# An adapter by its own columns and rows, loaded by 4 transfers a pair, and a second stage written out

## The chip, the cores and the metric
The kernel runs on one core of one Trainium2 chip. The time is the device time of one execution in microseconds; the time before is the median of three runs. Work is spread over TensorE (PE; its weight loads are shown as PEld), VectorE (DVE), ScalarE (ACT), GpSimd (POOL) and SyncE (SP), which here only issues transfers. The transfers of all engines run on the same 16 DMA engines.

## What is computed
`x` is 64 sequences of 64 tokens of 512 features. Four layers are added to it one after the other, each on the sum so far:

```python
x = x + L0(x)   # per sequence a 64x64 matrix, picked out of 200, on the token axis
x = x + L1(x)   # attention, 8 heads on 4 key groups, window of 256 keys, paged key/value pool
x = x + L2(x)   # per sequence one of 16 experts: a 512x512 matrix and a bias
x = x + L3(x)   # x @ W.T plus an adapter, per sequence one of 8
# L3, the adapter:
xa    = einsum('btd,brd->btr', x, A[adapter_idx])     # A: 8 x 16 x 512
delta = einsum('btr,bor->bto', xa, Bm[adapter_idx])   # Bm: 8 x 512 x 16
H + delta * scalings[adapter_idx][:, None, None]
```

All of it is float32.

## The kernel before
Two sequences make a pair: 128 rows, one partition each; there are 32 pairs. The first stage (to about 290 us) computes L0 and the projections of L1 pair by pair and writes `x1`, the queries and the new keys and values to DRAM. The second stage, `bodies` with `body(pr, attention, dense, adapted)` on each engine, does the rest. In body p the engines work on three pairs at once: the attention of pair p, the output projection and the expert of q = p - 1, and L3 of r = p - 2. The first four and the last four bodies are written out; between them a loop runs over two bodies at a time. Each engine works its own list in order; the engines are tied by semaphores alone.

Exact float32 products are made of three matmuls (`exact_products`, line 93): high by high, high by low, low by high, where the high part is a rounded copy in float32r and the low part what is left. Ordinary float32 matmuls (`values` line 1481, `expert` line 1506, `scores` line 1460) are used elsewhere.

L3 of pair r: `turn_x(XB3, ...)` turns x on TensorE into bank 7; ScalarE copies the high part to `XTH3` (line 1284), VectorE subtracts for the low part `XTL3` (line 1371). `dense3_high` (line 1552) multiplies the high part by both parts of `W`. `adapter` (line 1514) multiplies all 8 adapters' 128 columns of `A` (4 blocks of 128 features, three products each, 12 matmuls of 128 columns). VectorE takes the result times `adapt`, a table that is zero except for the rows of the pair's own adapters (`XAM`, line 1380), and splits it (`XAH`, `XAL`). `adapted_sum` (line 1519) multiplies by all rows of `B`: 3 matmuls of 512 columns into bank 6, where L3's dense part also stands. `out_sum` (line 1358) adds x, and SP stores the result.

Order on TensorE in a body (line 1562): scores 0, turn x, `turn(q, 6)` and `turn(q, 7)`, keys, `dense3_high`, `adapter`, `values(before, 3)`, scores 1, `turn(p, 0)` and `turn(p, 1)`, keys, `dense3_low`, `adapted_sum`, `output(q, 0, KC)` (12 matmuls), `values`, and then three more rounds of the like with `expert` among them. On ScalarE a body begins with the copy to `XTH3`, then `probs(q, 6)`, `probs(q, 7)`, `keys`, two `exp`. On VectorE `norm(p, 0)` (line 1340) follows those two exponentials, and `turn(p, 0)` waits for it.

Order on SP in a body (line 1204): queries `QB` and window masks `FM` of the next pair, `XB1`, the bias rows `BB`, `weights(0)`, the store of pair r, `weights(1)`. `weights(b)` (line 1213) loads 1 MB of expert matrix, `W` in the profile, after `landed(b)` (line 1207): it waits until the old rows of keys and values of a pair ahead have been gathered. GpSimd gathers them: `held(b)` (line 1147) issues three gathers from the pool after TensorE has used the buffer's last contents (`s_pv`), `fresh(b)` (line 1157) waits for each to land and then issues three gathers of new rows into the same buffers (lines 1152 and 1162 in the profile). Per body: held(0), fresh(0), held(1), fresh(1).

In the first stage the late weights (`Wo`, `W`, `A`, `B`) are loaded and split between the pairs: `late_high` on ScalarE, `late_low` on VectorE (line 627), in five pieces of 1024 columns, the last two after the last pair. The second stage begins when all are split (`first_stage_done`, line 1103).

## Time and profile before

| | us |
|---|---|
| median of three runs (1035.61 to 1037.2) | 1035.92 |
| the profiled execution | 1039.95 |
| its span, first to last instruction | 1038.1 |
| TensorE busy | 999.5 |
| VectorE busy | 660.5 |
| GpSimd busy | 542.8 |
| ScalarE busy | 537.7 |

The page gives busy times and shares, the views behind it the order of time on one engine and the busy time of a stretch. A row of the order of time has its start, its length, engine, line, operation, what it writes and reads, how many instructions stand together, and in brackets how long the engine had been idle before it and what released it. A float32 matmul stands there as two records. `SPq` is the queue of transfers that SP issues: the length of such a row is the issuing, not the transfer.

### The profile page before, as it was taken

What the parts mean: (1) busy time and instruction counts of PE and PEld (TensorE: products, weight loads), DVE (VectorE), ACT (ScalarE), POOL (GpSimd) and SP (SyncE); (2) the same over time, 40 slices, a digit from 0 to 9 for tenths busy, and PEclk for the clock granted to TensorE, in tenths of its full rate; (3) what the DMA queues carried; (4) which work ended last, traced back from release to release, by engine and by line L of the source; (5) the groups of instructions that cost most, each with busy time, mean ns of one, the idle gap of its engine ahead of it and who ended that gap; (6) DMA issues with size and microseconds to landing.
All of it is one profiled execution on the core that took longest, in us unless ns stands there. A gap on an engine that the chain in (4) does not pass through costs nothing.

```text
span 1038.1 us, 24050 instructions
## 1 busy us (share of the span) xinstructions
PE 999.5 (96%) x6438; PEld 714.4 (69%) x6438; DVE 660.5 (64%) x1928; ACT 537.7 (52%) x1337; POOL 542.8 (52%) x597
## 2 busy tenths in 40 slices
PE   8998999999768999999999999999999999999998
PEld 6676777767635777766777766677766677777666
DVE  5897898666744656556656556655655665565562
ACT  4347776667444544455445455554545545544551
POOL 3553644446675555556555555656645555555500
PEclk9999999999969999999999999999999999999999
DMA  4333453365447767777677777767777776777650
GB/s 142 115 126 125 137 171 126 104 201 190 148 123 224 211 194 240 229 205 245 205 215 228 219 202 224 219 196 232 223 213 197 233 210 205 216 237 205 201 201 21
DMA packets 95338, 196.17 MB, mean 189 GB/s; under 512 B 31346, under 2 KB 40114, under 8 KB 87110
## 3 DMA queue, kind: packets, MB, share of 16 engines
q1 hardware_dynamic: 63942, 149.49, 45.8%
q0 software_dynamic: 30784, 44.16, 15.5%
q10 hardware_dynamic: 576, 2.10, 0.6%
q8 instruction: 15, 0.25, 0.1%
q14 instruction: 21, 0.17, 0.1%
HBM read 195.08 MB, written 33.56 MB: 220 GB/s over the span
## 4 chain that ended last, share of the span: by engine, by line
PE 68%; issue 1%; POOL 1%; DMA 1%; DVE 0%; ACT 0%; POOLq 0%; SPq 0%; DVEq 0%; ACTq 0%
PE bank L93 15%; PE bank L1506 12%; PE bank L1460 9%; PE bank L1481 9%; PE bank L1468 8%; PE bank L1556 6%; PE bank L1436 4%; PE bank L1447 3%; PE bank L1560 3%; DMA W<-in_w 1%; POOL KV L1152 0%; DMA KVE<-in_pool,idxs_e 0%; POOL KVE L1162 0%; POOL KV L1162 0%; PE bank L1527 0%
## 5 line engine op out<-in xcount | busy, mean ns | idle before, releaser
L1266 ACT ACTIVATE PR<-SM,nb 128x336 f32<-128x336 f32 x256 | 147.5, 585 | 6.5 <-DVE nb L1338 6.3
L1162 POOL DMA_INDIRECT KV<-kv_scratch,idxs x96 | 96.6, 1007 | 101.0 <-DMA KV<-in_pool,idxs 77.0
L1162 POOL DMA_INDIRECT KVE<-kv_scratch,idxs_e x93 | 93.4, 1004 | 95.6 <-DMA KVE<-in_pool,idxs_e 71.0
L1257 ACT ACTIVATE PT<-bank 112x384 f32<-112x384 f32 x256 | 111.4, 489 | 56.1 <-PE bank L1468 55.1
L1506 PE MATMUL bank<-W,XT 128*64 128x512 f32 x512 | 126.2, 609 | 3.7 <-DMA W<-in_w 3.7
L1152 POOL DMA_INDIRECT KV<-in_pool,idxs x96 | 98.8, 1029 | 49.2 <-issue 24.8
L1152 POOL DMA_INDIRECT KVE<-in_pool,idxs_e x90 | 92.9, 1032 | 54.5 <-issue 30.0
L93 PE MATMUL bank<-wqh,XTH 128*128 128x512 f32 x256 | 106.5, 416 | 9.0 <-DVE XTL L506 6.0
L1468 PE MATMUL bank<-ident,PR 128*112 128x128 f32 x768 | 108.8, 278 | 2.6 <-DVE PR L1345 2.6
L1468 PEld LDWEIGHTS bank<-ident,PR 128*112 128x112 f32 x768 | 83.5, 134 | 34.4 <-DVE PR L1345 19.8
L93 PE MATMUL bank<-wql,XTH 128*128 128x512 f32 x256 | 101.8, 398 | 0.0
L93 PE MATMUL bank<-wqh,XTL 128*128 128x512 f32 x256 | 101.5, 397 | 0.0
L1345 DVE TENSOR_SCALAR PR<-PR,rinv 128x336 f32<-128x336 f32 x256 | 94.7, 411 | 4.5
L795 POOL TENSOR_TENSOR RT<-RT,SW 128x384 f32<-128x384 f32 x31 | 31.4, 1014 | 124.3 <-DVE SW L515 124.3
L1257 ACT ACTIVATE XT<-bank 128x512 f32<-128x512 f32 x32 | 19.1, 598 | 142.8 <-PE bank L1436 142.8
L1334 DVE CUSTOM_DVE_ANT_0 SM<-bank,early 128x336 f32<-128x336 f32 x128 | 64.9, 507 | 34.5 <-PE bank L1460 21.2
L1334 DVE CUSTOM_DVE_ANT_0 SM<-bank,FM 128x336 f32<-128x336 f32 x128 | 64.8, 506 | 27.9 <-PE bank L1460 16.8
L1342 DVE RECIPROCAL rinv<-rs 128x2 f32<-128x2 f32 x128 | 20.6, 161 | 88.9 <-ACT PR L1266 88.9
L1257 ACT ACTIVATE OTH<-bank 128x256 fp32r<-128x256 f32 x64 | 24.5, 384 | 93.3 <-PE bank L1481 93.3
L93 PEld LDWEIGHTS bank<-wqh,XTH 128*128 128x128 f32 x256 | 48.9, 191 | 26.1 <-DVE XTL L506 13.3
L1506 PEld LDWEIGHTS bank<-W,XT 128*64 128x64 f32 x512 | 31.5, 136 | 51.3 <-issue 39.2
L1328 DVE TENSOR_TENSOR OTL<-bank,OTH 128x256 fp32r<-128x256 f32 x64 | 27.2, 424 | 59.7 <-ACT OTH L1257 59.5
(204 smaller groups left out, 2338.0 us busy)
## 6 DMA issues: line engine op xcount, KB each, us to landing
W<-in_w SPq DMA_DIRECT2D x64, 1024.0 KB, 5.6
X<-in_x SPq DMA_DIRECT2D x32, 256.0 KB, 2.9
x_scratch<-X SPq DMA_DIRECT2D x32, 256.0 KB, 2.0
qt_scratch<-QT SPq DMA_DIRECT2D x32, 256.0 KB, 2.9
XB<-x_scratch SPq DMA_DIRECT2D x32, 256.0 KB
BB<-in_b SPq DMA_DIRECT2D x64, 128.0 KB
out_dram<-XO SPq DMA_DIRECT2D x32, 256.0 KB
kv_scratch<-KVR SPq DMA_DIRECT2D x31, 256.0 KB, 3.1
```

The lines of the kernel that those rows point to most:

```text
L93: last = mm(out, l, r, start=start and i == 0, stop=stop and i == len(todo) - 1)
L1152: pool.indirect_dma_start(out=KV[k][:, c, :], out_offset=None, in_=t["pool"], in_offset=bass.IndirectOffsetOnAxis(ap=idxs[k][:, c:c + 1], ...
L1162: pool.indirect_dma_start(out=KV[k][:, c, :], out_offset=None, in_=kv_d, in_offset=bass.IndirectOffsetOnAxis(ap=idxs[k][:, NCH + c:NCH + c ...
L1257: return nc.scalar.activation(dst, src, ACT.Copy)
L1266: nc.scalar.activation(PR[u % 2][:, :], SM[u % 2][:, :], ACT.Exp, bias=nb[:, u:u + 1], scale=SCALE, accum_out=rs[:, u:u + 1]).then_inc(s_e, 1)
L1334: v.tensor_tensor_reduce(out=SM[u % 2][:, :], in0=bank[u % 2][:, 0:SPAN], in1=FM[k][:, :], scale=1.0, scalar=-3e38, op0=ALU.add, op1=ALU.m ...
L1345: v.tensor_scalar(PR[g2][:, :], PR[g2][:, :], rinv[:, 2 * j + g2:2 * j + g2 + 1], None, ALU.mult).then_inc(s_pn, 1)
L1460: mm(bank[g2][:, 0:SPAN], QB[pr.par][rows, b, 2 * gp:2 * gp + 2, :].rearrange("p c t -> p (c t)"), KT[b][rows, gp, :], start=True, stop=Tr ...
L1468: last = nc.tensor.transpose(bank[2 + u % 2][0:CH, c * P:(c + 1) * P], PR[u % 2][:, c * CH:(c + 1) * CH], ident[:, :])
L1481: last = mm(bank[5][g2 * HD:(g2 + 1) * HD, gp * P:(gp + 1) * P], KV[2 * pr.par + b][:, c, (G + g) * HD:(G + g + 1) * HD], PT[g2][:, c, :], ...
L1506: last = mm(bank[6][half * T:(half + 1) * T, :], XT2[:, k, half, :], W2[pr.par][half][:, k * D:(k + 1) * D], start=(k == 0), stop=(k == KC ...
L1556: mm(bank[6][:, :], XTH3[:, k, :], w[:, k, :], start=k == 0 and w is w3_h, stop=False)
```

## The change
The adapter no longer multiplies by all 8 adapters and masks. For each sequence of the pair SP loads its own adapter's columns of `A` and its own rows of `B`.

- In the first stage `A` is kept on the chip in `AS`, each adapter's 16 columns repeated four times (64 columns), in float32. `B`, scaled by `scal`, is split; high part and low part are written to DRAM twice each (`bs_d`, 64 rows for each adapter: high, high, low, low).
- In the second stage SP issues four transfers a body, `adapter_columns(p - 1)`, behind `weights(0)` and the store and ahead of `weights(1)`: `AG` (two of 128 KB, from `AS`) and `BG` (two of 128 KB, from `bs_d`). They wait for the pair before to be done with the buffers (`s_xa`, `s_l3`).
- ScalarE makes, besides the high part, an exact copy of the turned x, `XT3`. VectorE takes the low part from it. The adapter waits for it and for `AG`.
- `adapter` becomes 8 float32 matmuls of 64 columns by 64 rows' results (each sequence with its own columns). The result stands four times on the partitions; VectorE puts the high part and the low part where the rows of `BG` need them (`XA`), and `adapted_sum` becomes one matmul of 512 columns. It moves behind the first half of `output`.
- `bodies` of the second stage is written out for all 34 bodies.
- In the first stage `adapt`, its load and one of the five pieces of late weights go; `scale_b`, `adapter_high`, `adapter_low` and four stores (`store_b`) come in.

```diff
+        AS = sb("AS", [P, NA * KC, 4, RANK])
+                def scale_b():
+                    dve.wait_ge(s_wlate, 16 * 6)
+                    v.tensor_scalar(b_raw, b_raw, scal[:, 0:1], None, ALU.mult).then_inc(s_bsc, 1)
+
+                def adapter_low():
+                    dve.wait_ge(s_wlh, 3)
+                    split(BSH, BSL, b_raw).then_inc(s_wl, 1)
-                between.update({27: late_low(0), 28: late_low(1), 29: late_low(2),
-                                31: in_turn(late_low(3), late_low(4))})
+                between.update({27: late_low(0), 28: late_low(1), 29: adapter_low, 30: late_low(2), 31: late_low(3)})
+                def store_b():
+                    sp.wait_ge(s_wl, 3)
+                    for g in range(4):
+                        sp.dma_start(bs_d[:, g], (BSH, BSL)[g // 2].bitcast(F32)).then_inc(s_bso, 16)
+                def adapter_high():
+                    act.wait_ge(s_bsc, 1)
+                    copy(AS[:, :, :, :], a_raw.rearrange("p (e r) -> p e r", r=RANK).unsqueeze(2).to_broadcast(
+                        [P, NA * KC, 4, RANK]))
+                    copy(BSH, b_raw).then_inc(s_wlh, 1)
...
             def bodies(eng, body):
-                for n in range(4):
-                    body(Pair(n // 2, n % 2), True, n >= 1, n >= 2)
-                with eng.Fori(2, PAIRS // 2 - 1) as i:
-                    body(Pair(i, 0), True, True, True)
-                    body(Pair(i, 1), True, True, True)
-                for n in range(PAIRS - 2, PAIRS + 2):
-                    body(Pair(n // 2, n % 2), n < PAIRS, n <= PAIRS, True)
+                for n in range(PAIRS + 2):
+                    body(Pair(n // 2, n % 2), n < PAIRS, 1 <= n <= PAIRS, n >= 2)
...
+                    def adapter_columns(q):
+                        numbers = [sp.value_load(aid[0:1, bass.ds(q * 2 + b, 1)], min_val=0, max_val=NA - 1)
+                                   for b in range(2)]
+                        wait(sp, s_xa, q)
+                        for b, e in enumerate(numbers):
+                            sp.dma_start(AG[:, b, :], AS[:, :, :, :].rearrange("p (e k) s r -> p e (k s r)", e=NA)
+                                         [:, bass.ds(e, 1)].rearrange("p o c -> p (o c)")).then_inc(s_ag, 16)
+                        wait(sp, s_l3, q)
+                        for b, e in enumerate(numbers):
+                            sp.dma_start(BG[b * T:(b + 1) * T, :].bitcast(F32), bs_d[bass.ds(e, 1)]
+                                         .rearrange("o g r n -> (o g r) n")).then_inc(s_bg, 16)
...
                     if adapted:
                         store(pr.move(-2))
+                    if dense:
+                        adapter_columns(p - 1)
                     if not attention:
                         return
                     weights(1)
...
                         copy(XTH3[:, :, :].rearrange("p k t -> p (k t)"), bank[7][:, :]).then_inc(s_xt3h, 1)
+                        copy(XT3[:, :, :].rearrange("p k t -> p (k t)"), bank[7][:, :]).then_inc(s_xt3f, 1)
...
-                        v.tensor_tensor(XAM[:, :, :], bank[1 if last_dense(p) else 7][:, 0:P].rearrange("p (b t) -> p b t", b=2),
-                                        adapt[:, bass.ds(r * 2, 2)].unsqueeze(2).to_broadcast([P, 2, T]),
-                                        ALU.mult).then_inc(s_xam, 1)
-                        xam = XAM[:, :, :].rearrange("p b t -> p (b t)")
+                        xa = bank[1 if last_dense(p) else 7][:, 0:T]
+                        v.tensor_copy(XAH[:, :], xa).then_inc(s_xah, 1)
+                        v.tensor_scalar(XAM[:, :], xa, sel[:, 1:2], None, ALU.mult).then_inc(s_xam, 1)
+                        dve.wait_ge(s_xah, at(r, 1, 0))
                         dve.wait_ge(s_xam, at(r, 1, 0))
-                        v.tensor_copy(XAH[:, :], xam).then_inc(s_xah, 1)
-                        dve.wait_ge(s_xah, at(r, 1, 0))
-                        low(XAL[:, :], xam, XAH[:, :]).then_inc(s_xal, 1)
+                        wait(dve, s_l3, r)
+                        for b in range(2):
+                            rows = slice(b * T, (b + 1) * T)
+                            v.scalar_tensor_tensor(XA[rows, rows], XAH[rows, :].bitcast(F32), sel[rows, 0:1],
+                                                   XAM[rows, :], ALU.mult, ALU.add).then_inc(s_xal, 1)
...
                 def adapter(r, of):
-                    pe.wait_ge(s_xt3, at(r, 1, 0))
-                    exact_products(mm, bank[of][:, 0:P], [(a_h[:, k, :], a_l[:, k, :], *x3t[k]) for k in range(KC)],
-                                   True, True).then_inc(s_xa, 1)
+                    pe.wait_ge(s_xt3f, at(r, 1, 0))
+                    pe.wait_ge(s_ag, at(r, 32, 31))
+                    for k in range(KC):
+                        for b in range(2):
+                            rows = slice(b * T, (b + 1) * T)
+                            last = mm(bank[of][rows, 0:T], AG[:, b, k * T:(k + 1) * T], XT3[:, k, rows],
+                                      start=k == 0, stop=k == KC - 1, skip_group_check=True)
+                    last.then_inc(s_xa, 1)
 
                 def adapted_sum(r, of):
-                    pe.wait_ge(s_xal, at(r, 1, 0))
-                    exact_products(mm, bank[of][:, :], [(XAH[:, :], XAL[:, :], b_h[:, 0, :], b_l[:, 0, :])],
-                                   False, True).then_inc(s_l3, 1)
+                    pe.wait_ge(s_xal, at(r, 2, 1))
+                    pe.wait_ge(s_bg, at(r, 32, 31))
+                    mm(bank[of][:, :], XA[:, :], BG[:, :], start=False, stop=True).then_inc(s_l3, 1)
...
                     if adapted:
-                        dense3_low()
+                        dense3_low(r)
+                    if dense:
+                        if adapted:
+                            pe.wait_ge(s_xah, at(r, 1, 0))
+                            pe.wait_ge(s_xam, at(r, 1, 0))
+                        output(q, 0, 2)
+                    if adapted:
                         adapted_sum(r, 6)
                     if dense:
-                        if adapted:
-                            pe.wait_ge(s_xam, at(r, 1, 0))
-                        output(q, 0, KC)
+                        output(q, 2, KC)
```

## Rows read from the trace of the kernel before

**Rows 1.** The page: busy time (share) and instructions of TensorE; the loads of `W`.
```profile
PE 999.5 (96%) x6438; PEld 714.4 (69%) x6438; DVE 660.5 (64%) x1928; ACT 537.7 (52%) x1337; POOL 542.8 (52%) x597
...
W<-in_w SPq DMA_DIRECT2D x64, 1024.0 KB, 5.6
```

**Rows 2.** Busy time by stretch; columns: stretch, length, engines, clock, DMA share, GB/s.
```profile
345.00:1010.00 665.00, 665.00 (x4805) 468.20 (x4805) 398.55 (x1354) 333.92 (x943) 362.19 (x399) 1.00 0.73 217
```

**Rows 3.** TensorE in order of time, one pair (body of an even pair).
```profile
608.34 0.48 PE L1556 MATMUL bank<-wlh,XTH 128*128 128x512 f32 x1
...
610.28 0.22 PE L93 MATMUL bank<-XTH,wlh 128*128 128x128 f32 x1
...
611.66 0.88 PE L1481 MATMUL bank<-PT,KV 112*64 112x128 f32 x12
612.47 0.84 PE L1460 MATMUL bank<-KT,early 64*128 64x336 f32 x4
...
615.18 0.39 PE L93 MATMUL bank<-wlh,XAH 128*128 128x512 f32 x1
...
615.88 0.40 PE L93 MATMUL bank<-wlh,OTH 128*128 128x512 f32 x1
...
621.87 1.94 PE L1506 MATMUL bank<-W,XT 128*64 128x512 f32 x8
623.64 0.83 PE L1481 MATMUL bank<-PT,KVE 112*64 112x128 f32 x12
...
630.90 0.48 PE L1556 MATMUL bank<-wlh,XTH 128*128 128x512 f32 x1
```

**Rows 4.** The transfers that SP issues, in order of time, early and in the middle.
```profile
354.91 0.35 SPq L1217 DMA_DIRECT2D W<-in_w  x1
...
486.90 0.34 SPq L1217 DMA_DIRECT2D W<-in_w  x1
...
615.63 1.28 SPq L1225 DMA_DIRECT2D BB<-in_b  x2
621.34 0.34 SPq L1217 DMA_DIRECT2D W<-in_w  x1
621.97 0.36 SPq L1193 DMA_DIRECT2D out_dram<-XO  x1
631.82 0.34 SPq L1217 DMA_DIRECT2D W<-in_w  x1
```

**Rows 5.** Busy time by stretch: between loads of `W`, and two dense microseconds.
```profile
399.60:409.70 10.10, 10.10 (x82) 7.52 (x82) 6.38 (x22) 5.26 (x16) 5.39 (x7) 1.00 0.67 210
409.70:422.50 12.80, 12.80 (x88) 8.68 (x89) 7.48 (x26) 6.09 (x17) 6.81 (x8) 1.00 0.80 225
624.00:625.00 1.00, 1.00 (x14) 0.52 (x9) 0.78 (x4) 0.38 (x1) 0.00 (x0) 1.00 0.99 401
638.00:639.00 1.00, 1.00 (x6) 0.81 (x5) 0.75 (x4) 0.79 (x4) 0.70 (x2) 1.00 0.96 299
```

**Rows 6.** GpSimd in order of time: a pair's first gather, early and in the middle.
```profile
402.94 0.99 POOL L1152 DMA_INDIRECT KVE<-in_pool,idxs_e  x1 [0.31 <-issue]
...
625.48 1.36 POOL L1152 DMA_INDIRECT KVE<-in_pool,idxs_e  x1 [1.58 <-PE bank L1481]
```

**Rows 7.** TensorE in order of time, two bodies that are written out.
```profile
969.14 0.48 PE L1556 MATMUL bank<-wlh,XTH 128*128 128x512 f32 x1
...
991.70 0.48 PE L1556 MATMUL bank<-wlh,XTH 128*128 128x512 f32 x1
```

**Rows 8.** ScalarE, VectorE and TensorE in order of time, between `XTH3` and `turn(p, 0)`.
```profile
607.66 0.60 ACT L1257 ACTIVATE XTH<-bank 128x512 fp32r<-128x512 f32 x1 [2.06 <-PE bank L1436]
...
610.71 0.70 DVE L1345 TENSOR_SCALAR PR<-PR,rinv 128x336 f32<-128x336 f32 x2
...
613.23 0.87 PE L1468 MATMUL bank<-ident,PR 128*112 128x128 f32 x6
```

**Rows 9.** VectorE in order of time, at the switch of stages.
```profile
286.85 2.35 DVE L590 TENSOR_TENSOR wll<-wlr,wlh 128x1024 fp32r<-128x1024 f32 x2
```

More of the change, by code:

```diff
@@ L129, in build @@
         eid = sb("eid", [1, NB], I32)
-        adapt = sb("adapt", [P, NB])
+        aid = sb("aid", [1, NB], I32)
+        sel = sb("sel", [P, 2])
         KVE = sb("KVE", [CH, 2 * NCH * KVW])
@@ L137, in build @@
         FM_e = [early[:, D + i * SPAN:D + (i + 1) * SPAN] for i in range(2)]
-        NWL = KC * D * 2 + KC * P + D
+        NWL = KC * D * 2
+        NWR = NWL + KC * P + D
         wlh = sb("wlh", [P, NWL], F32R)
         wll = sb("wll", [P, NWL], F32R)
+        AS = sb("AS", [P, NA * KC, 4, RANK])
         def late(tile, which):
-            a, n = {"wo": (0, D), "w3": (KC * D, D), "a": (2 * KC * D, P), "b": (2 * KC * D + KC * P, D)}[which]
-            k = 1 if which == "b" else KC
-            return tile[:, a:a + k * n].rearrange("p (k n) -> p k n", k=k)
+            a = {"wo": 0, "w3": KC * D}[which]
+            return tile[:, a:a + KC * D].rearrange("p (k n) -> p k n", k=KC)
         s_const = sem("const_ready")
@@ L173, in build @@
         s_wl = sem("late_split")
+        s_bsc = sem("b_scaled")
+        s_bso = sem("b_stored")
         s_xth = sem("x1t_high")
@@ L211, in sa @@
                 return pa.enter_context(nc.sbuf_tensor(name, shape, dt))
-            wlr = sa("wlr", [P, NWL])
+            wlr = sa("wlr", [P, NWR])
+            a_raw = wlr[:, NWL:NWL + KC * P]
+            b_raw = wlr[:, NWL + KC * P:NWR]
             wqkv = wlr[:, 0:KC * 1024].rearrange("p (k n) -> p k n", k=KC)
@@ L287, in build @@
             phys = flat[:, 0:SPAN].rearrange("p (m u) -> p m u", u=BLOCK)
+            BSH, BSL = (trig[:, :, :, :].rearrange("p a b c -> p (a b c)")[:, i * D:(i + 1) * D].bitcast(F32R)
+                        for i in range(2))
             none, some = (trig[0:CH, 3 + i, :, :].rearrange("p b c -> p (b c)")[:, 0:NCH * NB] for i in range(2))
@@ L484, in indices @@
                     yield
-                    step(v.tensor_scalar(pns[:, :], pni[:, :], 4, None, ALU.arith_shift_right))
+                    step(v.tensor_scalar(pns[:, :], pni[:, :], 4, 1, ALU.arith_shift_right, ALU.bitwise_and))
                     yield
@@ L489, in indices @@
                     yield
-                    step(v.tensor_copy(adf[:, :], adi[:, :]))
+                    step(v.tensor_copy(sel[:, 1:2], pnf[:, 0:1]))
                     yield
-                    step(v.tensor_scalar(adapt[:, :], adf[:, :], pnf[:, 0:1], scal[:, 0:1], ALU.is_equal, ALU.mult))
+                    step(v.tensor_scalar(sel[:, 0:1], sel[:, 1:2], -2.0, 1.0, ALU.mult, ALU.add))
                     yield
@@ L640, in _ @@
                 between.update({15: go_on(4), 16: go_on(4), 17: go_on(3), 18: go_on(2), 19: go_on(2), 20: go_on(2)})
-                between.update({21: go_on(1), 23: go_on(2), 26: go_on(4)})
-                between.update({27: late_low(0), 28: late_low(1), 29: late_low(2),
-                                31: in_turn(late_low(3), late_low(4))})
+                between.update({21: go_on(1), 23: go_on(2), 26: in_turn(go_on(4), scale_b)})
+                between.update({27: late_low(0), 28: late_low(1), 29: adapter_low, 30: late_low(2), 31: late_low(3)})
                 bodies(dve, body, between)
@@ L738, in _ @@
                     28: first_pair,
+                    30: store_b,
                     12: tables_out,
@@ L922, in _ @@
                 bodies(act, body, {6: lambda: sines(2, EARLY, PAIRS)} |
-                       {26: in_turn(late_high(0), late_high(1))} | {p: late_high(p - 25) for p in (27, 28, 29)})
+                       {26: in_turn(late_high(0), late_high(1)), 27: adapter_high, 28: late_high(2), 29: late_high(3)})
             @block.tensor
@@ L1059, in build @@
             XTL3 = sbt("XTL3", [P, KC, P], F32R)
-            XAM = sbt("XAM", [P, 2, T])
-            XAH = sbt("XAH", [P, P], F32R)
-            XAL = sbt("XAL", [P, P], F32R)
+            AG = sbt("AG", [P, 2, KC * T])
+            BG = sbt("BG", [P, D], F32R)
+            XT3 = sbt("XT3", [P, KC, P])
+            XAH = sbt("XAH", [P, T], F32R)
+            XAM = sbt("XAM", [P, T])
+            XA = sbt("XA", [P, P], F32R)
             s_reg = s_reg_e + [sem(f"gather_args{i}") for i in range(2, 4)]
@@ L1095, in build @@
             s_xt3 = sem("x3t_ready")
+            s_ag = sem("a_gathered")
+            s_bg = sem("b_gathered")
+            s_xt3f = sem("x3t_whole")
             s_xa = sem("xa_done")
@@ L1537, in last_output @@
                     adapter(r, 1)
+                    pe.wait_ge(s_xt3, at(r, 1, 0))
                     output(q, 0, KC)
```

27 lines of the change are left out of this document (14 added, 13 removed).

## The prediction

> **What bounds the kernel now.** I read the page first, then the busy time by stretch, then TensorE's order of time through one pair, then the SP queue and the DMA by stretch, last GpSimd. TensorE is busy 999.5 of 1038.1 us [rows 1], and in the second stage, from 345 to 1010, without a gap at a granted clock of 1.00, that is 2.4 GHz [rows 2]. One pair takes 630.90 - 608.34 = 22.56 us on it [rows 3], so 29 pairs (654 us) are TensorE's own time, and a saved matmul is saved time as long as nothing else is nearly as slow.
>
> Something is. SP loads each expert matrix `W` (1 MB, 5.6 us to landing, [rows 1]) only after the gathers of the pair ahead have landed, and GpSimd issues the next gathers only after the last have landed. Call the load by `weights(0)` W0 and that by `weights(1)` W1; the store of the output stands behind W0 [rows 4]. This ring of W0, gathers, W1, gathers runs once a pair. In the middle of the run GpSimd sits 1.58 us on a release by TensorE before it starts a pair's gathers [rows 6]: there the ring waits for TensorE. But near 400 us the same gather starts 0.31 us behind the one before it, released by nothing of TensorE's [rows 6]: there the ring runs at its own speed. Six rounds of that, W0 to W0, take (486.90 - 354.91) / 6 = 22.0 us [rows 4]. So the ring's own round is only 0.56 us shorter than TensorE's 22.56. It is made of DMA work more than of latency: the DMA share is 0.67 in the stretch from W0 to W1 and 0.80 from W1 to W0 [rows 5]; the pair's idle DMA time is 10.1 x 0.33 + 12.8 x 0.20 = 3.3 + 2.6 us.
>
> **The change, part by part.** *TensorE, adapter.* Removed: twelve matmuls of 128 columns, 611.66 - 610.28 = 1.38 us [rows 3]. Added: eight float32 matmuls with 64 weight columns and 64 moving columns. A float32 matmul of this kind is recorded twice (`values` has 6 and shows 12), so 16 records. No row has this shape. The nearest is `values`, 64 weight columns and 128 moving: 12 records in 612.47 - 611.66 = 0.81 us, 67 ns each [rows 3]. From above, the 128 by 128 matmuls removed cost 1.38 / 12 = 115 ns. From below, `expert` moves 512 columns in (623.64 - 621.87) / 8 = 221 ns, so 64 columns would be 28 ns if nothing but columns counted [rows 3]. That gives 0.44 to 1.84 us; I take `values`, whose weights have the same width: 1.08, a saving of 0.30 (between -0.46 and 0.94).
> *TensorE, sum.* Three matmuls of 512 columns from 615.18 to 615.88, 0.70 us, become one, 0.23: 0.47 saved [rows 3]. Moving it behind half of `output` changes no amount of work.
> Together 0.77 us a pair, so a pair is 21.79 us of TensorE, and 32 pairs would give 24.6 us.
>
> *ScalarE* gets a copy of 128x512, 0.60 us as the one before it [rows 8], ahead of the two copies of `probs`, of `keys` and of two exponentials on its queue; VectorE's `norm` follows them, and TensorE's `turn(p, 0)` needs it. `norm` ends at 611.41 and `turn` starts at 613.23 [rows 8]: 1.8 us of cover against 0.60 of copy and 0.30 by which TensorE comes sooner. It costs nothing here; without cover it would cost up to 0.60 a pair. VectorE has four short operations for three, two of them on half the partitions, and TensorE now has six matmuls of `output` (1.4 us) before it needs their result: nothing.
>
> *SP and the DMA engines.* Four transfers a pair: two of 128 KB inside the on-chip memory (AG, 1 KB rows) and two of 128 KB from DRAM (BG, 2 KB rows). They stand behind W0 and the store and ahead of W1. Their waits (`s_xa`, `s_l3`) are met by then, since `store` ahead of them already waits for the sum. On SP itself they hide: the two issues of `BB` take 1.28 us, so four take some 2.6 us and the reading of two numbers, and SP sits from 622.33 to 631.82 [rows 4]. On the DMA engines they do not hide so well. At full share the engines move 401 GB/s with the 8 KB rows of W and 299 GB/s among smaller rows [rows 5], so 0.52 MB is 1.3 to 1.75 us of all engines, in the stretch W0 to W1, where the next gathers are due and whose end starts W1. That stretch idles 3.3 us, the denser one 2.6; taking the denser one as what latency leaves, 0.7 us can go into idle time and 0.6 to 1.05 lengthens the round. I take 0.85. Both ends: nothing (all in the 3.3 us), and all 1.75. So the ring's round becomes 22.0 + 0.85 = 22.85 us, from 22.0 to 23.75. That is over TensorE's new 21.79, and AG ties TensorE to it: in the slow early rounds W0 is issued at 354.91, and the adapter that needs the same round's AG starts eleven periods before 610.28, at 362.12, only 7.2 us later [rows 3, 4]. AG lies behind 1.3 MB on its queue; W alone lands in 5.6 us, and 0.5 MB more at 299 to 401 GB/s makes 6.9 to 7.3 us, with the gathers in between some 8.5. So TensorE falls back 1.3 us once and then waits for AG every pair.
>
> The Trainium skill says, in "DMA: Bandwidth & Descriptors", section "Queues, rings and completion order", that each DMA engine takes turns between the queue rows that have work, a packet at a time. By that a gather's packets would wait for nearly all of the added ones, the round would take up the whole 1.3 to 1.75 us, and the sum would be 1056 to 1069, the upper end of the forecast's own range; no row here shows the two queues alone against each other.
>
> *Written out instead of looped.* The last pairs of the second stage are written out already: 991.70 - 969.14 = 22.56 us [rows 7], as in the loop [rows 3]. I take nothing either way; a pair would show it. The Trainium skill says, in "Runtime: NRT & Kernel Launch", section "Instruction fetch mechanics", that a taken branch outside the current window stalls for instructions and that full unrolling is preferred. By that this edit would give time; the two equal periods do not bear it out.
>
> *First stage.* One split of weights fewer stands behind the last rotation: VectorE's last two take 2.35 us [rows 9], so the switch of stages gains between 0 and 1.2, I take 0.6. The scaling, the copies and the four stores of `B` stand between pairs on VectorE, ScalarE and SP; ScalarE's longer step (a 128x2048 copy) may hold TensorE up to 1.2 us once, the store up to as much. I take 0 for both and keep the 2.4 in the range.
>
> **Sum, for the ring as the bound.** 29 pairs x (22.85 - 22.56) = +8.4; three pairs at the ends, not tied to it, x -0.77 = -2.3; fall-back +1.3; switch -0.6: +6.8 us. The profiled execution took 1039.95 us, 1.85 of it outside the span, 4.0 above the median; the difference is set against the median, 1035.92: **1042.7 us**. With nothing added to the ring (22.0): -16.2 - 1.6, 1018. With all of it (23.75): +34.5 - 1.6, 1069.
>
> **Rivals.** *TensorE stays the bound*: the ring keeps under 21.79, AG is always there. For it: GpSimd has time to spare in the middle of the run [rows 6]; against it: the ring alone, without the new transfers, takes 22.0. Time: -24.6 - 0.6, 1010.7. *The ring binds, but the transfers go into its idle time*: it decides at 0.55 us; under that the result is faster, 1018 to 1034. For it: 3.3 us of idle in that very stretch; against it: most of that is the wait for a landing before the next load may start. *The small matmuls are no cheaper than those removed* (115 ns): TensorE's pair is then 22.55, and with the ring's 22.85 the forecast hardly moves, to 1045. Slower ends on the ring alone: each 0.1 us beyond 0.61 us on a round costs 2.9 us.
>
> **How the numbers follow.** About 0.2% (2.1 us) is what a measurement of this kernel can tell from no change: 1033.8 to 1038.0, which is 0.55 to 0.69 us on the ring. Ring lengthened by more (the forecast): 0.50. Between: 0.11. Less, ring still the bound: 0.22. TensorE the bound: 0.17. So faster 0.39, same 0.11, slower 0.50. The forecast's own range is 1038 to 1069; the whole range reaches down to TensorE's case and up to 1.48 us on the ring: 1010 to 1061, leaving out half of TensorE's case and the last tenth of the forecast's.
>
> **What would show it.** W0 to W0 in the written-out pairs: 22.85 if right, 21.8 if TensorE binds. TensorE's idle time before the adapter, put down to the DMA of AG: about 1 us a pair, against none. GpSimd's wait for TensorE gone in the middle of the run. Sixteen records of the adapter in 1.1 us, the sum's matmul alone with 0.23. DMA share from W0 to W1 near 0.8. I am wrong if AG lands well before its use although the ring is slow, or if TensorE waits at `turn(p, 0)` for `norm` instead.

## The result and the profile after

The changed kernel takes 1104.26 us (median; 1102.39 to 1108.57) beside 1036.56 (1035.61 to 1040.33) for the kernel before on the same chip: 1.065 times as long, 95% interval 1.061 to 1.069. That is 41.6 us above the forecast and 43 above the upper end of the range. The direction is the forecast's; the size is not.

The page of the changed kernel (answers to [rows 1]): busy time, the DMA queues (packets, MB, share of 16 engines), and two groups (count | busy, mean ns | idle before, releaser).

```profile
PE 990.2 (90%) x6502; PEld 691.4 (63%) x6502; DVE 663.1 (60%) x1963; ACT 550.9 (50%) x1370; POOL 536.8 (49%) x597
...
q1 hardware_dynamic: 78296, 167.30, 50.5%
q0 software_dynamic: 30784, 44.16, 15.8%
...
q8 instruction: 48, 0.79, 0.3%
...
L1189 POOL DMA_INDIRECT KV<-kv_scratch,idxs x96 | 97.1, 1011 | 159.7 <-DMA KV<-in_pool,idxs 135.3
...
L1566 PE MATMUL bank<-XT,AG 128*64 128x64 f32 x512 | 26.1, 254 | 69.9 <-DMA AG<-AS 69.9
```

TensorE is busy for 9 us less than before, in a span of 1101.2 us instead of 1038.1. The adapter alone waits 69.9 us for AG. The busy time by stretch, on TensorE alone (stretch, length, busy, clock, DMA share, GB/s): the second stage, and one stretch from W0 to W1 (answers to [rows 2, 5]).

```profile
345.00:1010.00 665.00, 603.47 (x4427) 0.94 0.79 220
602.73:614.80 12.07, 9.24 (x76) 0.92 0.81 216
```

SP's transfers in order of time (start, us), one round from W0 to W0 (answers to [rows 4]):

```profile
602.73 0.36 SPq L1244 DMA_DIRECT2D W<-in_w  x1
603.13 0.42 SPq L1220 DMA_DIRECT2D out_dram<-XO  x1
605.56 1.23 SPq L1260 DMA_DIRECT2D AG<-AS  x2
606.98 1.22 SPq L1264 DMA_DIRECT2D BG<-bs_scratch  x2
614.80 0.36 SPq L1244 DMA_DIRECT2D W<-in_w  x1
...
626.99 0.36 SPq L1244 DMA_DIRECT2D W<-in_w  x1
```

TensorE in order of time, the adapters of two pairs and one sum (answers to [rows 3]):

```profile
613.75 1.12 PE L1566 MATMUL bank<-XT,AG 128*64 128x64 f32 x16 [2.83 <-DMA AG<-AS]
614.63 1.52 PE L1527 MATMUL bank<-PT,KVE 112*64 112x128 f32 x12
...
621.88 0.39 PE L1573 MATMUL bank<-BG,XA 128*128 128x512 f32 x1
622.11 0.40 PE L93 MATMUL bank<-wlh,OTH 128*128 128x512 f32 x1
...
637.77 0.69 PE L1566 MATMUL bank<-XT,AG 128*64 128x64 f32 x16
638.29 0.83 PE L1527 MATMUL bank<-PT,KV 112*64 112x128 f32 x12
```

AG, issued at 605.56, is there 8.2 us later, and TensorE has stood idle for 2.83 us. Where it doesn't wait, the adapter takes 638.29 - 637.77 = 0.52 us and the sum 0.23. So the work on TensorE fell by more than forecast, and the time rose all the same.

### The profile page after: what moved, and what is told of

It reads as the page before. It is cut to its first block and busy times, and to the rows that moved or that the text cites. A ratio compares the mean times of both kernels' runs of the same rounds, so it can differ in the third digit from the quotient of the medians.

```text
span 1101.2 us, 23093 instructions
## 1 busy us (share of the span) xinstructions
PE 990.2 (90%) x6502; PEld 691.4 (63%) x6502; DVE 663.1 (60%) x1963; ACT 550.9 (50%) x1370; POOL 536.8 (49%) x597
## 5 line engine op out<-in xcount | busy, mean ns | idle before, releaser
L1189 POOL DMA_INDIRECT KVE<-kv_scratch,idxs_e x93 | 94.4, 1015 | 154.5 <-DMA KVE<-in_pool,idxs_e 133.9
L1514 PE MATMUL bank<-ident,PR 128*112 128x128 f32 x768 | 116.7, 292 | 2.7 <-DVE PR L1387 2.7
L1514 PEld LDWEIGHTS bank<-ident,PR 128*112 128x112 f32 x768 | 89.8, 141 | 42.1 <-DVE PR L1387 22.2
L1179 POOL DMA_INDIRECT KV<-in_pool,idxs x96 | 95.7, 997 | 31.9 <-issue 28.3
L1298 ACT ACTIVATE XT<-bank 128x512 f32<-128x512 f32 x64 | 38.1, 595 | 134.5 <-PE bank L1482 134.5
L1179 POOL DMA_INDIRECT KVE<-in_pool,idxs_e x90 | 89.9, 999 | 28.0 <-issue 28.0
L1566 PE MATMUL bank<-XT,AG 128*64 128x64 f32 x512 | 26.1, 254 | 69.9 <-DMA AG<-AS 69.9
L1566 PEld LDWEIGHTS bank<-XT,AG 128*64 128x64 f32 x512 | 22.0, 162 | 82.2 <-issue 82.2
```

Source lines behind the costliest of these rows:

```text
L1179: pool.indirect_dma_start(out=KV[k][:, c, :], out_offset=None, in_=t["pool"], in_offset=bass.IndirectOffsetOnAxis(ap=idxs[k][:, c:c + 1], ...
L1189: pool.indirect_dma_start(out=KV[k][:, c, :], out_offset=None, in_=kv_d, in_offset=bass.IndirectOffsetOnAxis(ap=idxs[k][:, NCH + c:NCH + c ...
L1298: return nc.scalar.activation(dst, src, ACT.Copy)
L1514: last = nc.tensor.transpose(bank[2 + u % 2][0:CH, c * P:(c + 1) * P], PR[u % 2][:, c * CH:(c + 1) * CH], ident[:, :])
L1566: last = mm(bank[of][rows, 0:T], AG[:, b, k * T:(k + 1) * T], XT3[:, k, rows], start=k == 0, stop=k == KC - 1, skip_group_check=True)
```

## The experiments

The ring of the prediction (W0, gathers, W1, gathers) is the measure in all of them: its round is the time between two W0 22 rounds apart, divided by 22. The two stretches are means over the loads from 420 to 980 us.

```
kernel                              time us  ratio (95%)           first, last W0   round   W0-W1  W1-W0
before                              1036.6   -                     422.57, 916.44   22.45    9.9   12.5
after                               1104.3   1.065 (1.061-1.069)   406.70, 951.03   24.74   12.0   12.8
e1  before, written out             1037.0   1.000 (0.998-1.002)   418.03, 915.18   22.60    9.8   12.9
e2  after, four transfers once      1040.0   1.000 (0.996-1.003)   402.28, 897.77   22.52    9.7   12.9
e3  after, two buffers              1111.1   1.070 (1.067-1.074)   407.86, 958.09   25.01   12.2   12.8
e4  before, plus four transfers     1100.5   1.061 (1.058-1.064)   405.66, 948.74   24.69   12.1   12.6
e5  e2 without bias rows            1016.6   0.980 (0.977-0.983)   420.91, 898.72   21.72    9.8   11.4
e6  e1 without bias rows            1035.4   0.999 (0.998-1.001)   415.51, 908.76   22.42   10.4   11.5
e7  after, AG alone                 1076.1   1.038 (1.034-1.043)   403.39, 926.81   23.79   10.7   13.1
e8  after, BG alone                 1076.9   1.039 (1.036-1.042)   401.89, 925.80   23.81   10.9   12.9
e10 copies, masks by VectorE        1020.1   0.983 (0.979-0.988)   414.07, 880.15   21.19    9.9   10.9
e11 e1, masks by VectorE            1037.4   1.001 (0.999-1.004)   415.38, 912.37   22.59   11.1   11.6
e12 two buffers, ahead of W0        1066.6   1.026 (1.021-1.032)   406.19, 920.79   23.39    9.9   13.7
e13 copies                          1061.5   1.022 (1.017-1.026)   414.02, 913.28   22.69    9.6   13.1
e14 e10, first copy of rows later   1009.8   0.975 (0.971-0.979)   402.32, 868.85   21.21    9.9   10.8
e15 two buffers, behind W1          1061.6   1.023 (1.018-1.028)   403.66, 912.25   23.12    9.5   13.8
e16 two buffers, behind a gather    1089.3   1.051 (1.046-1.055)   407.67, 939.85   24.19   13.2   11.1
e17 e14, load of B later            1012.8   0.978 (0.974-0.982)   401.65, 870.92   21.33    9.7   11.2
e18 e15, masks by VectorE           1060.7   1.026 (1.024-1.028)   401.50, 907.58   23.00    9.4   13.7
```

**Which part of the change costs.** The theory is that the four transfers lengthen the ring and that TensorE is tied to it. The rivals are the code written out (e1), something on the engines or in the clock (e2), and the late landing of AG alone, on which TensorE waits (e3, e4).

e1 is the kernel before with the loop replaced:
```diff
-                with eng.Fori(2, PAIRS // 2 - 1) as i:
-                    body(Pair(i, 0), True, True, True)
...
+                for n in range(PAIRS + 2):
+                    body(Pair(n // 2, n % 2), n < PAIRS, 1 <= n <= PAIRS, n >= 2)
```


> The kernel before with one part of the change alone: its second stage written out as 34 bodies instead of a loop, everything else as it was. The theory that the four transfers lengthen the ring of W loads and gathers: no difference, 1036 us within 0.5%, pair still 22.56 us. The rival that written-out code costs time (instructions fetched anew for every pair beside the other DMA work): slower, towards 1104 us, with waits on no semaphore or more traffic on the instruction queues.

Measured: no difference, 1.000 (0.998 to 1.002). The instruction queue moves 0.77 MB instead of 0.25; it costs no time.

e2 is the changed kernel with the four transfers for the first pair only:
```diff
-                    if dense:
+                    if isinstance(p, int) and p == 1:
                         adapter_columns(p - 1)
...
-                    pe.wait_ge(s_ag, at(r, 32, 31))
+                    pe.wait_ge(s_ag, 32)
```


> The changed kernel with its four transfers for the first pair only; all later pairs use the first pair's columns and rows, so their adapters are left out of the computation while every engine's instructions stay. If the transfers are the whole loss: the ring runs at its own 22.0 us a round and the adapter waits for no DMA, about 1018 us if the ring binds then, about 995 us if TensorE with its 21.2 us of work a pair binds. The rival that the loss lies in the new code on the engines or in the granted clock by itself: still 1090 to 1104 us.

Measured: the whole loss is gone, and so is the whole gain: 1.000 (0.996 to 1.003). Neither 1018 nor 995 us came: the round is 22.52 us, not the 22.0 of the prediction.

e3 is the changed kernel with two buffers for AG (and likewise BG), fetched in body `p` for pair `p`:
```diff
-            AG = sbt("AG", [P, 2, KC * T])
+            AG = [sbt(f"AG{i}", [P, 2, KC * T]) for i in range(2)]
...
-                    if dense:
-                        adapter_columns(p - 1)
+                    if attention:
+                        adapter_columns(pr)
```


> The changed kernel with two buffers each for AG and BG, fetched in the same place of SP's order but a whole pair earlier, so that TensorE no longer depends on a transfer issued just before. The ring theory: the same bytes in the same place, rounds from W0 to W0 still 24 to 25 us; TensorE then waits for W or the gathered keys instead of AG, 1085 to 1104 us. The rival that only the late landing of AG costs (ring fast enough by itself once TensorE does not wait): wait for AG gone, ring under 22.5 us, 995 to 1025 us.

e4 is the kernel before, written out, with transfers of the same size into buffers that nobody reads:
```diff
                         store(pr.move(-2))
+                    if dense:
+                        adapter_columns(p - 1)
```


> The kernel before, written out, with four transfers of the same size, row length and place in SP's order into buffers that nobody reads; TensorE, VectorE and ScalarE do exactly what they did. The ring theory: the round goes from at most 22.56 to about 24.7 us and TensorE ends up waiting for W or keys, 29 x 2.1 = 62 us more less the lead of two loaded pairs, 1075 to 1100 us. The rival (late AG alone): nobody waits for these, 1036 to 1042 us.

Measured: both as slow as the changed kernel, e3 7 us above its range and e4 at the upper end of its own. What TensorE waited for from 345 to 960 us (total, times, longest), e2, e3 and e4 in this order:

```profile
PE bank L1493 <- DMA KVE<-kv_scratch,idxs_e: 11.2, 10, 2.5
PE bank L1493 <- DMA KV<-kv_scratch,idxs: 9.1, 9, 2.0
PE bank L1552 <- DMA W<-in_w: 0.5, 1, 0.5
```
```profile
PE bank L1494 <- DMA KV<-kv_scratch,idxs: 23.2, 12, 4.2
PE bank L1494 <- DMA KVE<-kv_scratch,idxs_e: 22.8, 12, 3.1
PE bank L1553 <- DMA W<-in_w: 7.4, 9, 1.3
```
```profile
PE bank L1462 <- DMA KVE<-kv_scratch,idxs_e: 14.0, 9, 3.0
PE bank L1462 <- DMA KV<-kv_scratch,idxs: 8.9, 8, 2.9
PE bank L1521 <- DMA W<-in_w: 3.1, 5, 0.9
```

KV and KVE are the gathered keys and values. In e3 the wait for AG is gone, and the rows add up to 53.4 us for gathered rows and W, where the changed kernel waits 54.6 us for AG in the same stretch. So AG is only the place where TensorE meets the ring. e4 shows that the old engines' work doesn't matter: 0.52 MB a pair beside it make 22.60 into 24.69 us. The granted clock isn't the cause either. TensorE's busy time and clock from 345 to 960 us, e4 and then the changed kernel:

```profile
345.00:960.00 615.00, 588.41 (x4074) 0.99 0.78 220
```
```profile
345.00:960.00 615.00, 557.95 (x4097) 0.95 0.79 220
```

One has 0.99, the other 0.95, and their rounds are 24.69 and 24.74.

**How near the ring is to TensorE without the transfers.** In e5 and e6 one more load is taken off the ring, the 0.26 MB of bias rows a pair, in e5 from e2 and in e6 from e1:
```diff
-                        bias_rows()
+                        if isinstance(p, int) and p < 2:
+                            bias_rows()
```


> The changed kernel with its four transfers for the first pair only, and in addition the two bias transfers (BB, 0.26 MB a pair, in the stretch from W1 to W0) for the first two pairs only; the adapters and the bias of later pairs are left out of the computation, the engines do the same instructions. The run with the four transfers once stayed at 1040 us with a round of 22.6. The theory that the ring by itself needs about 22.6 and so hid TensorE's saving of 1.33 us a pair: a shorter ring, 21.2 to 21.6 us a round, and 995 to 1015 us. The rival that something else of the changed kernel holds the pair at 22.6 (TensorE's clock, the copies on ScalarE): still 1030 to 1040 us.

> The kernel before, written out, with the two bias transfers (BB) for the first two pairs only; the bias of later pairs is left out of the computation. If the ring and TensorE bind at nearly the same 22.5 us: TensorE's 22.56 stays, 1030 to 1036 us, and GpSimd waits more for TensorE. If the kernel before was held by the ring alone: towards 1010 us.

Measured: e2 gets 2% faster by it (1.6 us above the upper end of e5's range), e1 no faster. TensorE from 560 to 780 us, e5 and then e6, is busy without a gap in both:

```profile
560.00:780.00 220.00, 220.00 (x1710) 1.00 0.70 213
```
```profile
560.00:780.00 220.00, 220.00 (x1592) 1.00 0.67 208
```

So the kernel before was held by TensorE and had a ring of nearly the same length right behind it. A saving on TensorE alone could give nothing.

**Bytes or packets.** e7 and e8 fetch one of the two for every pair and the other only once, here e7:
```diff
-                        wait(sp, s_l3, q)
-                        for b, e in enumerate(numbers):
+                        for b, e in enumerate(numbers if q == 0 else []):
                             sp.dma_start(BG[b * T:(b + 1) * T, :].bitcast(F32), bs_d[bass.ds(e, 1)]
```


> The changed kernel with the two transfers of AG for every pair and those of BG for the first only (the row part of later adapters is left out). If DMA time goes by bytes: half of the 2.2 us that the four transfers put on a round, 23.7 us, about 1070 us. If it goes by the number of packets: more than half, 23.9 to 24.2. If only the dependence on AG costs: as all four, 1104 us.

> The changed kernel with the two transfers of BG for every pair and those of AG for the first only (the column part of later adapters is left out). If DMA time goes by bytes: 23.7 us a round, about 1070 us. If by the number of packets: less than half, 23.2 to 23.5 us, 1055 to 1065 us. If only the late AG costs: no loss, 1040 us as with all four fetched once.

Measured: 23.79 and 23.81 us, 1.27 and 1.29 above e2, a little over half of the 2.22 each. By the pages of e7, e8 and e2, AG adds (73336 - 64408) / 31 = 288 packets a pair to queue q1 and BG (69368 - 64408) / 31 = 160. So the number of packets alone doesn't decide, unless the other route (AG from the chip, BG from DRAM) happens to make up for it, which no run separates; bytes (0.26 MB each) or the number of transfers (two each) may. e8 has no AG to wait for after the first pair and loses as much: the rival of the late AG falls again.

**Without DMA.** In e13 ScalarE copies AG and BG by an address that it reads per pair; all of B is loaded on chip once (2 MB). e10 has in addition VectorE copying the window masks that were 0.34 MB of DMA a pair; e11 is the control, these masks alone in e1:
```diff
+                    for b, e in enumerate(numbers):
+                        copy(AG[:, b, :], AS[:, :, :, :].rearrange("p (e k) s r -> p e (k s r)", e=NA)
+                             [:, bass.ds(e, 1)].rearrange("p o c -> p (o c)")).then_inc(s_ag, 1)
...
+                        copy(BG[rows, :], BS[rows, bass.ds(e, 1), :].rearrange("p o c -> p (o c)")).then_inc(s_bg, 1)
...
+                        v.tensor_copy(FM[k][:, :], mask[:, bass.ds(m0, SPAN)]).then_inc(s_fm[k], 1)
```


> The changed kernel with AG and BG copied by ScalarE instead of DMA, the window masks by DMA as they were; the whole computation stands. The ring theory: as with the transfers made once only, the ring at 22.6 us hides TensorE's saving, 1035 to 1042 us. The rival that the changed kernel's loss came from anything other than the four transfers: 1060 us and more.

> The changed kernel with no DMA for AG and BG: ScalarE copies the adapter's columns and rows from on-chip memory by an address that it reads per pair, in its 3.8 us gap ahead of the copy of XT2 (all of B is loaded once, 2 MB); and the two window masks of a pair (FM, 0.34 MB, on the ring in the stretch from W1 to W0) are copied by VectorE instead of DMA. The whole computation stands. The ring theory, with 1.2 us a round for 0.26 MB: 22.6 - 1.6 = 21.0 us, TensorE with 21.2 us binds, 1000 to 1015 us, faster than both kernels. If ScalarE's or VectorE's copies come into TensorE's way: 1020 to 1040.

> The kernel before, written out, with the two window masks copied by VectorE instead of DMA, nothing else changed. If TensorE with 22.56 us a pair and the ring bound it together: 1032 to 1038 us, as TensorE stays. If only the ring did: 1005 to 1020 us.

Measured: e11 nothing, as TensorE holds it. e13 missed its forecast by 20 us, and e10, at 1020.1, lies above the ring theory's 1000 to 1015, for a reason at one place. TensorE in e10, and below it in e14 (`early` holds a buffer of queries):

```profile
346.65 3.68 PE L1564 MATMUL bank<-W,XT 128*64 128x512 f32 x8 [22.71 <-ACT XT L1283]
```
```profile
342.62 1.49 PE L1524 MATMUL bank<-KT,early 64*128 64x336 f32 x4 [8.43 <-DMA early<-qt_scratch]
```

ScalarE stood waiting for the load of B, which stood behind two loads of W, and TensorE behind ScalarE. e13 has the same stall, 22.9 us; without it e13 would be at 1039, as e2, but that is subtracted, not run. e14 makes the first pair's copy of B's rows a body later, and e17 also puts the load of B behind the second pair's small transfers:
```diff
+                    if isinstance(p, int) and p == 2:
+                        own_rows(0)
```


> As the run with ScalarE's copies of AG and BG and VectorE's copies of the window masks, which had one stall of 22.7 us where ScalarE waited for the one load of all of B; here the first pair's copy of B's rows stands a body later on ScalarE. The whole computation stands. The ring theory: that stall goes and nothing takes its place, 1020 - 22 = 998 us, between 995 and 1005. If the load of B delays the ring's first rounds all the same: 1005 to 1018 us.

> As the run before with both kinds of copies (1009.8 us), which still had one stall of 8.4 us where TensorE waited for the queries QB, queued behind the one load of all of B; here that load stands behind the second pair's QB, XB and BB. The whole computation stands. If that stall is all that is left beside TensorE's own work: 1010 - 8 = 1002 us. If the 2 MB only move the stall on to W, to the gathers or to the copy of B's rows: 1005 to 1012 us.

Measured: 1009.8 and 1012.8 us. The 998 hoped for isn't reached: in e14 the load of B holds up the queries for 8.4 us, in e17 the gathers instead. Behind that TensorE runs free. In e14, three rows of `expert` and the adapter between two of them, and the stretch from 345 to 960 us:

```profile
634.99 1.94 PE L1570 MATMUL bank<-W,XT 128*64 128x512 f32 x8
...
646.07 0.69 PE L1584 MATMUL bank<-XT,AG 128*64 128x64 f32 x16
...
656.25 1.08 PE L1570 MATMUL bank<-W,XT 128*64 128x512 f32 x4
```
```profile
345.00:960.00 615.00, 615.00 (x4766) 1.00 0.70 214
```

A pair is 656.25 - 634.99 = 21.26 us, 1.30 below [rows 3]. e14 beats both kernels: 0.975 times the kernel before (0.971 to 0.979).

**Why idle DMA time took so little of it.** With two buffers the transfers can stand anywhere. e12 issues them ahead of W0, e15 right behind W1, e16 behind W0 but only when the first of the three gathers that W1 waits for has landed. Here e12, and e16's wait:
```diff
                         bias_rows()
+                        adapter_columns(pr)
...
+                            wait(sp, s_old[2 * ahead.par][0], at(ahead.i, 16, 15))
+                        adapter_columns(pr)
```


> The changed kernel with two buffers for AG and BG and their four transfers moved from behind W0 to ahead of it, behind the bias rows, in the stretch from W1 to W0. If a round pays for bytes wherever they stand: 24.5 to 25 us and 1100 to 1112 us, the stretch from W1 to W0 2.3 us longer and that from W0 to W1 back at 9.8. If the place decides (small transfers behind a load of 1 MB are dear, ahead of it they use idle time): under 23.5 us a round, 1040 to 1065 us.

> The changed kernel with two buffers for AG and BG and their four transfers directly behind W1 (ahead of QB) instead of directly behind W0. If bytes queued right behind a load of 1 MB cost their full time, since the gathers share the engines with them until they land: the stretch from W1 to W0 2.2 us longer, the round 24.6 to 25 us, 1100 to 1112 us. If the stretch from W1 to W0 absorbs them wherever they stand in it: 23.3 to 23.8 us, 1060 to 1072 us, as with the transfers behind the bias rows.

> The changed kernel with two buffers for AG and BG and their four transfers behind W0 as they were, but issued only once the first of the three gathers that W1 waits for has landed. If idle DMA time at the end of the stretch (2.3 us in which nearly nothing moves) can take transfers that are issued late enough: the stretch from W0 to W1 10 to 11 us instead of 12.1, the round 23.0 to 23.8 us, 1045 to 1070 us. If the transfers cost their 2.3 us in this stretch whatever the moment of issue: 24.6 to 25 us, 1100 to 1112 us.

Measured: behind W0 they cost 2.5 us a round (e3 against e2), late in that stretch 1.7, ahead of W0 0.9, right behind W1 0.6. So e15's first expectation, that the bytes right behind a load cost their full time, fell by 38 us; e12 is 1.6 us above the range for a place that decides. e16 came out between its two forecasts, at 1089.3 us, and is no clean price of idle time: its stretch from W0 to W1 got longer than in e3 (13.2 instead of 12.2 us), the other shorter (11.1 instead of 12.8), and TensorE waited 40.7 us for W from 345 to 960 us, against 7.4 in e3. The gathers' own issue comes first to understand the rest, GpSimd in e2 (in brackets, idle before and releaser):

```profile
612.56 1.01 POOL L1189 DMA_INDIRECT KV<-kv_scratch,idxs  x1 [1.91 <-DMA KV<-in_pool,idxs]
...
619.04 0.99 POOL L1179 DMA_INDIRECT KV<-in_pool,idxs  x1 [0.31 <-issue]
...
625.19 1.01 POOL L1189 DMA_INDIRECT KV<-kv_scratch,idxs  x1 [4.96 <-DMA KV<-in_pool,idxs]
```

Six gathers go out over 7.5 us after each load of W; then GpSimd and SP wait for them to land. DMA by queue (packets, MB, share; q1 is SP's, q0 the gathers), the last 2 us of a stretch from W1 to W0 (up to 536.25 and 637.21), in e2 and in e15:

```profile
q1 hardware_dynamic: 31, 0.04, 7.0%
q0 software_dynamic: 20, 0.02, 4.8%
```
```profile
q1 hardware_dynamic: 194, 0.32, 67.1%
q0 software_dynamic: 49, 0.04, 9.3%
```

In e2 nearly nothing moves there (0.11 MB in the mean of the rounds from 440 to 960 us): that idle time is waiting for a landing, and what is still queued behind the gathers can use it. In e15 q1 outlasts the gathers and uses it: the idle time of the stretch, length times idle share in the mean, falls from 2.8 to 1.3 us. From W0 to W1, where the four transfers are through by the time the gathers have landed, it falls from 3.2 in e2 to 2.8 in the changed kernel. What is left is how fast the gathers run meanwhile. The two queues in 3 us that begin 5 us after W0, in e2 and in the changed kernel:

```profile
q0 software_dynamic: 367, 0.54, 59.3%
q1 hardware_dynamic: 89, 0.15, 12.9%
```
```profile
q1 hardware_dynamic: 405, 0.51, 59.6%
q0 software_dynamic: 233, 0.40, 46.7%
```

In e2 the gathers have the engines nearly alone by then and move 0.54 MB; in the changed kernel they share them with AG and BG and move 0.40, and the rest goes later. In the mean of all rounds from 420 to 960 us it is 0.58 and 0.36 MB. In the other stretch SP's small transfers fill q1 anyway. Here 6 us that begin 4 us after W1, in e2 and in e15:

```profile
q1 hardware_dynamic: 660, 1.06, 63.3%
q0 software_dynamic: 405, 0.49, 35.9%
```
```profile
q1 hardware_dynamic: 795, 1.06, 61.2%
q0 software_dynamic: 408, 0.52, 32.4%
```

The gathers move 0.49 and 0.52 MB (0.55 and 0.52 in the mean of all rounds, with 1.06 and 0.97 on q1; in e10, with 0.86 on q1, it is 0.62). So with a full queue beside them it matters little how much stands on it. e18 tries this from the other side, e15 with the masks taken off that queue:
```diff
-                        sp.dma_start(FM[k][:, :], mask[:, bass.ds(m0, SPAN)]).then_inc(s_fm[k], 16)
+                        v.tensor_copy(FM[k][:, :], mask[:, bass.ds(m0, SPAN)]).then_inc(s_fm[k], 1)
```


> The changed kernel with two buffers for AG and BG, their four transfers directly behind W1 (0.6 us a round dearer than none in the run before), and the window masks copied by VectorE, which took 1.9 us out of the stretch from W1 to W0 where there were no transfers. The whole computation stands. If a transfer's price belongs to its place (this stretch takes it at 0.6 us): 23.2 - 1.9 = 21.3 us a round, TensorE binds, 1000 to 1012 us. If what decides is how much stands on SP's DMA queue while the gathers run, whichever transfers these are: 2.35 MB in the stretch, between 2.17 MB with 12.9 us and 2.69 MB with 13.8, so 13.2 + 9.5 = 22.7 us a round, 1035 to 1048 us.

Measured: 23.00 us a round against 23.12 for e15. The 0.34 MB that gave 2.0 us in the stretch from W1 without the transfers (12.9 in e2, 10.9 in e10) give 0.1 beside them. A price fixed by the place (21.3 us) is out, and so is my interpolation by bytes (22.7): the price goes up while q1 empties before the gathers have landed, and stays where it is once q1 outlasts them. In line with this, e18's q1 moves 0.12 MB in the mean of the last 2 us before W0 and that of e15 0.35: what was taken off is missing behind the gathers. That this saturation is the reason is still an inference from the two queues; the queue in the stretch from W0 to W1 was not varied in the same way, and no run separates the kind of transfer (masks, adapters) from its place in the queue.

## Why the prediction was wrong

- **TensorE, adapter and sum**: right in kind, the gain too small. 0.52 us instead of 1.08, 32 ns a record, near the lower bound of 28 that came from `expert`. `values`, from which I took 67 ns, moves twice the columns. The sum took its 0.23. The pair is 21.26 us (e14) instead of 21.79. It changed nothing in the time, since TensorE was not the bound.
- **The ring's own round, 22.0 us**: failed. The six rounds read between 354.91 and 486.90 [rows 4] were quick ones; 22 rounds of e2, where TensorE needs only 21.3, take 22.52 on average, and single ones between 21.5 and 24.8, so six are too few. So the kernel before already had both bounds at the same place, and the case "the ring binds, but the transfers hide" could not be faster than before: e2, with no transfers at all, is the kernel before's time.
- **The four transfers, 0.85 us a round**: the term that decided, mis-sized. They cost 24.74 - 22.52 = 2.2 us; of the 1.89 by which the round was missed, 1.37 lie here and 0.52 in the ring's own round. Two steps in it were wrong. The price of 1.3 to 1.75 us went by the highest rates [rows 5]; DMA busy time from W0 to W1, mean share times the table's length, rose from 0.67 x 9.7 = 6.5 in e2 to 0.77 x 12.0 = 9.2 us, by 2.7; that is 194 GB/s for the 0.52 MB. And 0.7 us of idle time was to take a part of it; by the same shares it fell only from 3.2 to 2.8, by 0.4, since the transfers are through by the time the gathers have landed. Together with the own round, 24.74 instead of 22.85.
- **The tie by AG**: right as a mechanism. AG was there 11.0 us after W0 in the round shown, where 8.5 had been put, and TensorE waited at the adapter in 26 of the bodies, 69.9 us in all, 2.7 each instead of 1. As a cause it is nothing: e3 takes the tie away and is no faster.
- **ScalarE, VectorE, written out**: nothing, as said. No wait for `norm` at `turn(p, 0)` took the place, and e1 settles the writing out. The Trainium skill says in "Runtime: NRT & Kernel Launch", section "Instruction fetch mechanics", that a taken branch out of the current window stalls for instructions and that full unrolling is preferred for it. Here it saved nothing: 1.000 (0.998 to 1.002).
- **The switch**: VectorE's last split ended 1.4 us sooner (one of 1.22 us from 286.57, against [rows 9]), but TensorE's next matmuls came only 0.2 sooner (292.37 and 292.60), behind a wait of 4.5 us for gathered rows in both kernels. The fall-back of 1.3 us was 2.95: TensorE stood 3.59 us at the first adapter.
- **The sum again**: the spans of the two profiled executions, 1101.2 and 1038.1 us, are 63.1 us apart. The first adapter comes 2.95 us later, the next 29 follow in (1059.22 - 342.66) / 29 = 24.71 us each instead of (993.65 - 339.71) / 29 = 22.55, which is 62.6, and what is behind them is 2.5 shorter (forecast 2.3). The medians are 67.7 us apart; the 4.6 us between the two differences are the spread of executions.

The first and the thirtieth adapter, in the kernel before and in the changed one:

```profile
339.71 0.22 PE L93 MATMUL bank<-XTH,wlh 128*128 128x128 f32 x1
...
993.65 0.22 PE L93 MATMUL bank<-XTH,wlh 128*128 128x128 f32 x1
```
```profile
342.66 0.69 PE L1566 MATMUL bank<-XT,AG 128*64 128x64 f32 x16 [3.59 <-DMA AG<-AS]
...
1059.22 0.69 PE L1566 MATMUL bank<-XT,AG 128*64 128x64 f32 x16 [0.42 <-DMA AG<-AS]
```

The signs named ahead came out as follows: the DMA share from W0 to W1 is near 0.8 (0.77 in the mean), TensorE stands idle before the adapter by AG, and GpSimd's wait for TensorE between 500 and 960 us fell from 47 us to 1.5; W0 to W0 is not 22.85. The Trainium skill says in "DMA: Bandwidth & Descriptors", section "Queues, rings and completion order", that an engine takes turns between queues, a packet at a time. It pointed the right way: the gathers give way to q1 in the rows above (0.40 instead of 0.54 MB), though the packets there, 405 and 233, don't show the turns themselves. By it I put 1056 to 1069 us, which fell short for the same reasons as the rest, the ring's own round and the rates by which the transfers were priced.

## What to carry to other kernels

Where two resources run at nearly the same period, a saving on one is worth nothing, and a load on the other lengthens the whole; take the slower one's own period from many rounds, best from a run in which the first has been relieved. Idle DMA time in which a loop waits for gathers to land was used in the main by transfers still queued behind them: 1.5 us of it in e15, against 0.4 in the changed kernel. In these runs small transfers were cheap where the gathers already shared the engines (0.6 to 0.9 us a round) and dear where they had them nearly alone (2.2 to 2.5). Data that is on the chip already is better selected by an engine with idle time and an address read at run time than fetched again by DMA, as long as its one-time load stands where nobody waits.

## What the runs showed of the hardware

- A float32 matmul with 64 weight columns and 64 moving columns leaves two records of 32 ns (16 in 0.52 us), against 67 ns with 128 moving columns [rows 3].
- After the wait of 2.83 us TensorE's granted clock was 0.50, that is 1.2 GHz; the adapter at 613.75 and `values` at 614.63 take 1.12 and 1.52 us, where the rows at 637.77 and 638.29 have 0.69 and 0.83. Yet the round is the one of e4, whose clock is 0.99: slower work on an engine that waits anyway cost nothing here. The stretch in the changed kernel (columns as above):

```profile
613.00:616.00 3.00, 2.25 (x28) 0.50 0.21 46
```

- Two transfers of 128 KB within the chip with 1 KB rows cost a round as much as two from DRAM with 2 KB rows: 23.79 and 23.81 us.
- ScalarE's two copies of AG (128x256) took 0.72 us and its two of BG (64x512) 1.27 in e10, and e14, with the same copies, keeps TensorE busy for all of 615 us.
